# One scattered row per token and tile slot selection on VectorE, in an attention and mixture-of-experts kernel

**Profile.** The page is one execution under the profiler, slowest core; times in us unless marked ns, Lnnn a source line. Parts: engine busy times, 40 slices in busy tenths (PEclk is TensorE's granted clock), DMA queues, the critical chain, the costliest instruction groups (busy, mean ns, idle before and its releaser), DMA issues.

```text
span 603.2 us, 12468 instructions
## 1 busy us (share of the span) xinstructions
PE 497.4 (82%) x2805; PEld 375.8 (62%) x2806; DVE 326.9 (54%) x1502; ACT 344.6 (57%) x1085; POOL 223.7 (37%) x248
## 2 busy tenths in 40 slices
PE   4288896979697887867896999999999999994772
PEld 3266664757475565633554888878777787883662
DVE  3146578886888898862561333333333333331596
ACT  1079676967696979703321566656565565663123
POOL 0000000162516163472552465555555555554000
PEclk9779999988988999888998999999999999998797
DMA  4877689767575732249943444445454544421992
GB/s 134 194 199 223 143 213 263 189 192 178 153 171 158 175 115 76 101 143 425 415 165 100 118 144 144 146 130 152 133 150 136 146 143 143 148 71 43 419 417 97
DMA packets 66969, 105.63 MB, mean 175 GB/s; under 512 B 9189, under 2 KB 52970, under 8 KB 65392
## 3 DMA queue, kind: packets, MB, share of 16 engines
q1 hardware_dynamic: 51696, 64.31, 39.1%
q0 software_dynamic: 10752, 25.29, 12.5%
q10 hardware_dynamic: 4480, 15.57, 6.6%
HBM read 62.92 MB, written 42.21 MB: 174 GB/s over the span
## 4 chain that ended last, share of the span: by engine, by line
PE 43%; DVE 13%; DMA 12%; issue 12%; POOL 10%; ACT 5%; SPq 2%; ACTq 2%; DVEq 1%; POOLq 0%
PE bank L680 18%; PE bank L696 9%; POOL routed L1321 8%; PE bank L672 5%; DMA routed<-rows,position 4%; DMA k_scratch<-k_lo 2%; PE bank L520 2%; DMA k_pack<-k_scratch 2%; PE bank L688 2%; DVE s_neg L975 2%; ACT probs L779 2%; PE bank L458 2%; DMA xt<-xT 1%; ACTq L863 1%; POOL expert_out L1334 1%
## 5 line engine op out<-in xcount | busy, mean ns | idle before, releaser
L1334 POOL DMA_INDIRECT expert_out<-rows,out_row x128 | 125.8, 983 | 106.6 <-issue 75.3
L779 ACT ACTIVATE probs<-s_neg,m_neg 128x128 f32<-128x128 f32 (+1 forms) x256 | 113.7, 447 | 47.7 <-DVE m_neg L975 47.0
L680 PE MATMUL bank<-expert_w,xgT 128*128 x512 | 136.4, 390 | 3.6 <-issue 3.5
L1321 POOL DMA_INDIRECT routed<-rows,position x96 | 93.5, 974 | 90.0 <-DVE e_one L1061 42.1
L680 PEld LDWEIGHTS bank<-expert_w,xgT 128*128 128x128 f32 x512 | 88.6, 193 | 24.0 <-issue 9.1
L975 DVE CUSTOM_DVE_ANT_0 s_neg<-bank,bias_sb 128x128 f32<-128x128 f32 (+1 forms) x256 | 78.2, 353 | 38.9 <-PE bank L490 31.0
L1249 DVE TENSOR_TENSOR out_row<-xg,again 128x1 int32<-128x1 f32 x128 | 21.5, 168 | 142.2 <-ACT eg L894 142.2
L900 ACT ACTIVATE rows<-bank,xg 128x256 f32<-128x256 f32 x128 | 60.7, 474 | 52.0 <-PE bank L696 51.8
L696 PE MATMUL bank<-expert_w,eaT 128*128 x256 | 78.0, 386 | 2.4 <-DVE eaT L1258 1.5
L490 PE MATMUL bank<-k_pack,q_pack 128*128 128x256 f32 (+1 forms) x128 | 57.3, 453 | 11.6 <-DMA k_pack<-k_scratch 10.5
L894 ACT ACTIVATE eg<-bank 128x128 f32<-128x128 f32 x128 | 35.5, 277 | 40.6 <-PE bank L680 38.5
(11 more groups left out here) (150 smaller groups left out, 706.4 us busy)
## 6 DMA issues: line engine op xcount, KB each, us to landing
xg<-routed SPq DMA_DIRECT2D x128, 129.0 KB, 2.1
expert_w<-expert_weights ACTq DMA_DIRECT2D x12, 1024.0 KB, 17.4
expert_w<-expert_out SPq DMA_DIRECT2D x16, 768.0 KB, 15.3
q_pack<-q_scratch SPq DMA_DIRECT2D x32, 256.0 KB, 5.0
routed<-empty SPq DMA_DIRECT2D x8, 516.0 KB, 11.9
k_pack<-k_scratch SPq DMA_DIRECT2D x16, 256.0 KB, 6.9
xt<-xT SPq DMA_DIRECT2D x9, 256.0 KB, 8.5
q_scratch<-q_hi SPq DMA_DIRECT2D x8, 256.0 KB
```

Of the source, the lines that this page charges most:

```text
L680: last = pe.matmul(S_BANK[k % 2][:, 0:2 * INTER], xgT[k % 4][:, c, :], w13_sb[c][:, bass.ds(e, 1), :].rearrange("p a n -> p (a n)"), start ...
L779: act.activation(probs[g % 2][qb][:, 2 * pair + r, :], s_neg[u][:, r, 0:n], ACT.Exp, bias=m_neg[:, u, r:r + 1], scale=-1.0, accum_out=row_ ...
L1321: pool.indirect_dma_start(routed, bass.IndirectOffsetOnAxis(ap=position[:, t, j:j + 1], axis=0), rows[:, t, j, :], None).then_inc(scattere ...
L1334: pool.indirect_dma_start(expert_out, bass.IndirectOffsetOnAxis(ap=out_row[:, k:k + 1], axis=0), ey[k], None, bounds_check=TOKENS * TOPK - ...
```

**Starting point.**

| Item | Before |
|---|---|
| Time, median of 3 runs | 608.54 us |
| The profiled execution's own time | 605.03 us |
| Its span in the trace | 603.2 us |
| TensorE matmul busy | 497.4 us (82%) |
| VectorE busy | 326.9 us (54%) |
| ScalarE busy | 344.6 us (57%) |
| GpSimd busy | 223.7 us (37%) |
| VectorE output row number (L1249), per slot | 168 ns, 128 times |
| Scatter into `routed` (L1321) | 974 ns, 96 times |

**Task.**

```python
def layer(x):                                  # x: 8 x 256 x 256, fp32
    x = layernorm(x + attention(x))            # 16 heads, 4 groups, causal, ALiBi with a square root
    xf = x.reshape(-1, 256)                    # 2048 tokens
    scores = sigmoid(xf @ gate_w.T)            # 32 experts
    idx = top 6 experts, out of the best 4 of 8 groups of experts
    w = scores[idx] / sum(scores[idx]) * 2.5
    c = zeros(T, 32).at[token, idx].add(w)
    act = silu(xf @ w11.T) * (xf @ w33.T)      # for every expert, inner width 128
    y = einsum('tei,te,edi->td', act, c, w22)
    shared = (silu(xf @ sw1.T) * (xf @ sw3.T)) @ sw2.T
    return layernorm(x + y + shared)
```

**Modification.** Each token now has one row of 275 numbers instead of six rows of 258: its 256 values, a zero, six expert numbers, six weights and six codes. The normalized values are written straight into that row, there are two such row buffers and two position buffers, and the same row is the source of all six scatters. In the expert loop VectorE compares the six expert numbers with the slot's expert, multiplies by weights and codes, and sums; this gives the weight and the code at the slot. The output row number of a slot is formed one step later than before.

```diff
-ROW = DIM + 2
+ROW = DIM + 1 + 3 * TOPK
+AT_BASE, AT_EXPERT, AT_WEIGHT, AT_CODE = DIM, DIM + 1, DIM + 1 + TOPK, DIM + 1 + 2 * TOPK
...
-        x1 = [sb(f"x1_{i}", [P, 2, DIM]) for i in range(2)]
+        rows = [sb(f"rows{i}", [P, 2, ROW]) for i in range(2)]
+        x1 = [rows[i][:, :, 0:DIM] for i in range(2)]
-        rows = sb("rows", [P, 2, TOPK, ROW])
...
+            pe.transpose(Q_BANK[:, P:2 * P], wide_e[:], ident)
...
-            def copy_x1_rows(b, par, t):
-                act.wait_ge(x1_ready, 2 * b + 2)
-                need(act, scattered, 16 * 2 * TOPK * b)
-                act.activation(rows[:, t, :, 0:DIM], x1[par][:, t, :].unsqueeze(1).to_broadcast([P, TOPK, DIM]),
-                               ACT.Copy).then_inc(rows_copied, 1)
...
                     act.activation(ey[at], DOWN[at % 2][:, 0:DIM], ACT.Copy,
-                                   scale=xg[at][:, DIM + 1:DIM + 2]).then_inc(ey_ready[at], 1)
+                                   scale=pick[:, at, 0:1]).then_inc(ey_ready[at], 1)
...
                 need(dve, x1t_ready, b - 1)
-                need(dve, rows_copied, 2 * (b - 1))
+                need(dve, scattered[par], 16 * 2 * TOPK * h)
...
-                    need(dve, codes_copied, 2 * b)
-                    op(18, dve.scalar_tensor_tensor(weight[:], top[:, :, 0:TOPK], ROUTE_SCALE,
+                    dve.tensor_copy(rows[par][:, :, AT_EXPERT:AT_EXPERT + TOPK], top_idx[:, :, 0:TOPK])
+                    op(18, dve.scalar_tensor_tensor(rows[par][:, :, AT_WEIGHT:AT_WEIGHT + TOPK],
+                                                    top[:, :, 0:TOPK], ROUTE_SCALE,
...
-                    need(dve, scattered, 16 * 2 * TOPK * b)
-                    op(24, dve.scalar_tensor_tensor(position[:], top_idx[:, :, 0:TOPK], float(REGION), rank[:],
+                    op(24, dve.scalar_tensor_tensor(position[par][:], top_idx[:, :, 0:TOPK], float(REGION), rank[:],
...
+            dve.tensor_copy(slot_e[:], Q_BANK[:, P:2 * P])
...
-                    dve.tensor_tensor(out_row[:, k:k + 1], xg[k][:, DIM:DIM + 1],
-                                      again[:, bass.ds(UNROLL * turn.turn + k, 1)], ALU.add)
+                    dve.scalar_tensor_tensor(
+                        pick_of[k % 2][:], xg[k][:, AT_EXPERT:AT_EXPERT + TOPK].unsqueeze(1).to_broadcast([P, 2, TOPK]),
+                        slot_e[:, bass.ds(UNROLL * turn.turn + k, 1)],
+                        xg[k][:, AT_WEIGHT:ROW].rearrange("p (a j) -> p a j", a=2), ALU.is_equal, ALU.mult)
                     dve.tensor_tensor(ea[k % 2][:], S_BANK[k % 2][:, INTER:2 * INTER], eg[k % 4][:], ALU.mult
                                       ).then_inc(e_act[k], 1)
+                    turn.wait(dve, e_act, k, 0)
+                    ins = dve.tensor_reduce(pick[:, k, :], pick_of[k % 2][:], AX.X, ALU.add)
...
                 if turn.exists(k, -1):
                     at = (k - 1) % UNROLL
+                    if turn.exists(k, 0):
+                        turn.wait(dve, e_act, k, 0)
+                    else:
+                        dve.wait_ge(last_picked, 1)
+                    dve.scalar_tensor_tensor(out_row[:, at:at + 1], pick[:, at, 1:2],
+                                             again[:, bass.ds(UNROLL * turn.turn + k - 1, 1)],
+                                             xg[at][:, AT_BASE:AT_BASE + 1], ALU.add, ALU.add)
                     turn.wait(dve, ea_turned, k, -1)
                     dve.tensor_copy(eaT[at % 2][:], T_BANK[at % 2][:, 0:P]).then_inc(ea_copied[at], 1)
...
-            def dispatch(b, par):
-                need_apart(pool, scattered, 16 * 2 * TOPK * b, passed)
-                pool.tensor_copy(rows[:, :, :, DIM:DIM + 1],
-                                 codes[:, bass.ds(2 * b, 2), :].unsqueeze(3)).then_inc(codes_copied, 1)
-                need_apart(pool, gate_step, GATE_STEPS * b + 18, passed)
-                pool.tensor_copy(rows[:, :, :, DIM + 1:ROW], weight[:].unsqueeze(3)).then_inc(codes_copied, 1)
+            def dispatch(b, par, h):
+                need_apart(pool, scattered[par], 16 * 2 * TOPK * h, passed)
+                pool.tensor_copy(rows[par][:, :, AT_CODE:AT_CODE + TOPK], codes[:, bass.ds(2 * b, 2), :]
+                                 ).then_inc(codes_copied, 1)
                 need_apart(pool, gate_step, GATE_STEPS * b + GATE_STEPS, passed)
-                need_apart(pool, codes_copied, 2 * b + 2, passed)
-                need_apart(pool, rows_copied, 2 * b + 2, passed)
+                need_apart(pool, codes_copied, b + 1, passed)
                 for t in range(2):
                     for j in range(TOPK):
                         pool.indirect_dma_start(
-                            routed, bass.IndirectOffsetOnAxis(ap=position[:, t, j:j + 1], axis=0),
-                            rows[:, t, j, :], None).then_inc(scattered, 16)
+                            routed, bass.IndirectOffsetOnAxis(ap=position[par][:, t, j:j + 1], axis=0),
+                            rows[par][:, t, :], None).then_inc(scattered[par], 16)
```

More of the change, by code:

```diff
@@ L47 @@
 W_ONE = 3 * INTER * KC
-FIN_STEPS = 17
+FIN_STEPS = 18
 NO_ROW = 1 << 20
@@ L169, in build @@
         top_inv = sb("top_inv", [P, 2])
-        weight = sb("weight", [P, 2, TOPK])
         onehot = sb("onehot", [P, 2, TOPK, EXPERTS])
@@ L175, in build @@
         rank = sb("rank", [P, 2, TOPK])
-        position = sb("position", [P, 2, TOPK], I32)
+        position = [sb(f"position{i}", [P, 2, TOPK], I32) for i in range(2)]
         cnt_i = sb("cnt_i", [P, EXPERTS], I32)
@@ L186, in build @@
         again = sb("again", [P, SLOTS])
+        wide_e = sb("wide_e", [P, P])
+        slot_e = sb("slot_e", [P, SLOTS])
         out_row = sb("out_row", [P, UNROLL], I32)
@@ L233, in build @@
         f_resid = [f_flat[:, 2048 + DIM * i:2048 + DIM * i + DIM] for i in range(F_DEEP)]
-        y_three = [rows[:, i].rearrange("p j n -> p (j n)")[:, 0:3 * DIM] for i in range(2)]
+        ey_all = sb("ey_all", [P, UNROLL * DIM], F32, late)
+        ey = [ey_all[:, DIM * k:DIM * k + DIM] for k in range(UNROLL)]
+        y_three = [ey_all[:, 4 * DIM * i:4 * DIM * i + 3 * DIM] for i in range(2)]
+        pick_of = [sb(f"pick_of{i}", [P, 2, TOPK], F32, late) for i in range(2)]
+        pick = sb("pick", [P, UNROLL, 2], F32, late)
         y_two = [attn_T[i][:, 0, :] for i in range(2)]
@@ L239, in build @@
         f_small = sb("f_small", [P, F_DEEP, 8, 2])
-        ey = [rows[:, k // 4, k % 4, 0:DIM] for k in range(UNROLL)]
         bank = [ctx.enter_context(nc.psum_tensor(f"bank{i}", [P, 512], F32)) for i in range(8)]
@@ L254, in build @@
         passed = sem("passed")
+        last_picked = sem("last_picked")
         q_projected, q_hi_ready, q_lo_ready = sem("q_projected"), sem("q_hi_ready"), sem("q_lo_ready")
@@ L268, in build @@
             sem("logits_ready"), sem("gate_exp"), sem("gate_step"), sem("ranks_ready"))
-        picks, rows_copied, codes_copied, scattered = (
-            sem("picks"), sem("rows_copied"), sem("codes_copied"), sem("scattered"))
+        picks, codes_copied = sem("picks"), sem("codes_copied")
+        scattered = [sem(f"scattered{i}") for i in range(2)]
         counts_ready, fin_step, pads_written = sem("counts_ready"), sem("fin_step"), sem("pads_written")
@@ L399, in keep_x1 @@
                 sp.wait_ge(x1t_copied, b + 1)
-                sp.dma_start(x_sum[:, bass.ds(2 * b, 2), :], x1[par][:]).then_inc(x1_kept[par], 16)
+                sp.dma_start(x_sum[:, bass.ds(2 * b, 2), :], x1[par]).then_inc(x1_kept[par], 16)
                 sp.dma_start(x1T_all[:, :, bass.ds(b * SEQ, SEQ)], x1T[par][:]).then_inc(x1_kept[par], 16)
@@ L422, in _ @@
             sp.wait_ge(pads_written, 16 * (BATCH + 1))
-            sp.wait_ge(scattered, 16 * 2 * TOPK * BATCH)
+            for i in range(2):
+                sp.wait_ge(scattered[i], 16 * 2 * TOPK * BATCH // 2)
             sp.wait_ge(fin_step, FIN_STEPS + 3)
@@ L839, in body @@
                             copy_x1t(b - 1, o, h - 1 + par)
-                        if two_behind and (g, u) in ((2, 3), (3, 3)):
-                            copy_x1_rows(b - 2, par, g - 2)
             split_q(0)
@@ L866, in _ @@
             shared_silu(0, 1)
-            for t in range(2):
-                copy_x1_rows(last_b - 1, 0, t)
             shared_silu(1, 0)
@@ L873, in _ @@
             shared_silu(2, 0)
-            for t in range(2):
-                copy_x1_rows(last_b, 1, t)
             shared_silu(2, 1)
@@ L1228, in _ @@
                                           ALU.subtract),
+                lambda: dve.tensor_copy(wide_e[:], col[7].to_broadcast([P, P])),
             ]
@@ L1248, in step @@
                     turn.wait(dve, ey_sent, k, 0, 16, again=-1)
-                    dve.tensor_tensor(out_row[:, k:k + 1], xg[k][:, DIM:DIM + 1],
-                                      again[:, bass.ds(UNROLL * turn.turn + k, 1)], ALU.add)
+                    dve.scalar_tensor_tensor(
```

(34 more changed lines are left out.)

**Effect.** Slower: a run takes 2.0% more time than it did.

The changed kernel takes 621.46 us (median of 10 runs, 615.91 to 624.96) where the kernel before took 608.14 us in the same runs: a ratio of 1.0205 (of the mean times; the medians alone give 1.0219), 95% interval 1.0162 to 1.0247. It is slower, by 1.6 to 2.5%. The profiled execution took 618.28 us, its span is 616.4 us, against 603.2 us before.

A forecast was written before the change was run, and what follows sets the result against it. VectorE was taken to pace the attention loop, the dispatch positions the tail and TensorE the expert loop. 608.5 - 4 (attention) - 1 (tail) + 1.5 (expert loop) = 605 us, between 596 and 615.

The forecast's parts named there:

- The attention loop: 115 to 265 us: ScalarE is freed of nearly 19 us, but VectorE paces; gain 4 us, hardly over 8.
- The tail: Last dispatch: second row buffer spares waiting for the landing before, but its positions hold it; gain 1 us at most.
- The expert loop: TensorE paces; VectorE's 0.3 to 0.4 us of new work nearly uses 0.49 us slack; 0.01 us a slot, 1.5 us lost.
- The strongest way to the slower side: Expert loop: VectorE's new chain overruns the slack by 0.1 us in each of 128 slots, costing 12.8 us; near 617 us.

**Why the prediction was wrong.**

The prediction was 605 us, no change, in a range up to 615 us; measured were 621.46 us, 2.05% slower (1.6 to 2.5%). The main cause is the order of VectorE's work in a slot of the expert loop. The reduction and the output row number stand ahead of the copy of the transposed product `eaT`, which ends some 0.35 us later in a slot. TensorE's instruction queue waits for that copy before it can do the register work of the next slot. At two of every eight slots this work includes a fetch of the numbers of the next four experts from a table, and there it no longer hides behind matmuls. With the same instructions and the copy ahead of the other two, the kernel took 604.12 us, 0.8% less than the kernel before, and the loop was back from 231.3 to 217.6 us (before: 216.8).

The attention loop, predicted as a gain of 4 us out of nearly 19 us freed on ScalarE: right in mechanism; its size shows only in a sum with the tail, below. VectorE paces this loop, and ScalarE's waits for it grew over the whole kernel from 47.0 to 61.2 us, with 16 copies of 1.48 us, 23.6 us in all, gone.

The tail, predicted as 1 us at most because the last dispatch waits for its positions and not for the copies: as far as the runs show, right. The last dispatch still starts on its positions, 1.29 us earlier in the profiled execution, and the first transpose of the expert loop comes 0.97 us earlier. The copies were no free term, though: before, the last of them ended at 305.31 us, 0.03 us ahead of the positions, so both had to come earlier. A single execution does not carry the size: the first copy of `eaT` comes at 330.3, 332.3 and 334.4 us in the three kernels with the new dispatch, and at 333.0 and 336.8 us in the two with the old one. Attention and tail together are worth an estimated 2 to 6 us: the time over the kernel before (the ratio less 1, times its median), less the growth of the loop in one execution, is 12.5 - 14.5 = -2.0 us with the change as it was made, 2.3 - 6.7 = -4.4 us with the fetches of every second group of four moved one slot sooner, and -4.9 - 0.8 = -5.7 us with the copy first. The same sum gives 10.5 - 8.9 = 1.6 us for the kernel before with two operations without use added in the expert loop, which changed nothing outside it, so the estimate is good to about 2 us at best.

The expert loop, predicted as a loss of 0.01 us in each of 128 slots, 1.5 us: this is the step that failed; the loop lost 14.5 us. The copy of `eaT` was rightly put 0.3 to 0.4 us later, in most slots still ahead of the weight load that reads it, and the plain slots keep their pitch of 1.63 us. But the 0.49 us between the copy and that load was taken for all the slack there is, and the reader of the copy is not only a weight load. Its wait sits on a register instruction of TensorE's queue, and all that the queue has to compute for the next slot comes behind it: in one slot of each trace with a fetch behind the wait it took 1.07 us from the wait to the next gate and up weight load before, 1.21 us after. With the wait passed 0.35 us later and the work 0.14 us longer, the queue is done after the array has run dry: 0.65 us of idle time there, where it was 0.15 us. At one of the two fetches in a turn of eight slots the pitch rose from 1.70 to 2.13 us, at the other from 1.80 to 2.28 us where no branch stands beside it. Behind the latter, two slots took 3.49 us together instead of 3.25: in one of them three register operations stand between the wait and the load that reads the copy, 0.31 us where a plain slot takes 0.10 us, and that load itself came 0.2 us late.

One row more would have warned. The slack was read at one slot, whose copy ends at 423.10 us and is used by a weight load at 423.59 us; there the rows stop. Behind that very wait stand the loop's branch and a fetch (0.54 us), and the next gate and up weight load of the kernel before is this one:

```profile
424.99 0.73 PEld L680 LDWEIGHTS bank<-expert_w,xgT 128*128 128x128 f32 x4 [0.94 <-issue]
```

So in that slot TensorE's weight loads already stood idle for 0.94 us behind the queue, before anything was delayed. The page before has the same in sum, 9.1 us of idle time put down to "issue" ahead of these weight loads.

The Trainium skill describes the queue in these terms (Perfetto Trace Analysis, "Sequencer Loop"): instructions for an engine are pushed on and wait in the engine's queue, control instructions are executed by the sequencer itself. The traces agree in part: the fetch began 0.23 us after the register instruction with the wait, before the change and after it, while a weight load that the program has between the two did not hold the fetch up (it started at 436.99 us, the fetch at 436.80). That load has a wait of its own, but it had been met by 435.98 us. Ahead of the loop a weight load whose wait was not yet met stands before the first fetch, and there the fetch did not run ahead: both began at 325.91 us, and together in the four other traces too. So it is not shown that the same wait on a weight load would have left the queue free.

Two tests bear the cause out from either side. Moving one of the two fetches of a turn ahead of that wait, with VectorE as slow to copy as in the change, brought the pitch there from 2.13 to 1.63 us and the time to 611.65 us, a ratio of 1.0037. Adding two operations without use ahead of the copy in the kernel before, with nothing else of the change, made it 1.72% slower (619.96 us), 10.2 us by the medians.

The strongest way to the slower side was put at 617 us, by an overrun of 0.1 us in each of the 128 slots. The mean loss, 14.5 us over 127 pitches, is 0.11 us, so the price was nearly right; but it falls on few slots and not on all, and the slack that was overrun is the queue's, not that of the load. Its chance, 0.17, was the smallest of the three. Two sums of the prediction are a little off, without weight here: 0.01 us in 128 slots is 1.3 us, and with the other gains the slower way ends at 616.3 us.

**What to carry to other kernels.**

Slack ahead of the next instruction of an engine is not the slack of its instruction queue. In this kernel the wait sat on a register instruction, and whatever the queue had to compute behind it also had to fit before the array ran dry. So read on to the engine's first load of the next slot, and do it at the slots with the most such work (fetches from a table, loop ends). And when work is added to an engine with idle time, put it behind the product that the bottleneck waits for: with the same instructions the kernel was 0.8% faster that way, and 2% slower with them ahead of it.

**What the runs showed of the hardware.**

The fetch of four experts from on-chip memory into a register of TensorE's queue is itself uneven, and here is what its 48 instances show in the changed kernel:

```profile
L710 PEldq TENSOR_LOAD <-packed_tab x48: 298/314/578, 325.9 to 561.0; - x48
```

Minimum, median and maximum are 298, 314 and 578 ns. With the register work around it the queue needed 1.07 us from its wait to the next gate and up weight load in one such slot of the kernel before, and 1.21 us in one of the changed kernel. Moved ahead of a wait that the queue takes anyway, the fetch cost nothing: the pitch there fell from 2.13 us to 1.63 us, that of a slot without a fetch.

The Trainium skill gives a floor of about 600 ns for a `tensor_load` (DMA: Bandwidth & Descriptors, "Latency and other measured facts"). All 48 here lie below it, so the measurement decides.
